# Distance attention: two spans of eight, and half a unit's weights made on VectorE

## The chip, the cores and the metric

The kernel runs on one core of a Trainium2 chip. The metric is the device time of one execution in microseconds. The kernel before has a median of 2718.05 us over 3 runs (2712.32 to 2721.19).

## The reference

Two pre-norm transformer layers on x of shape (1, 2048, 128). The change touches the first attention alone, which weighs by distance:

```python
HEADS = 16; DIMS = [64, 64, 64, 64]; EPS = 0.0001; P_POW = 2
P = X @ W_in + b_in                       # split in Q, K, V, G per head, 64 wide each
W = jnp.power(EPS + _cdist(Q, K), -P_POW) # _cdist = sqrt(max(|q|^2 + |k|^2 - 2 q.k, 0))
W = W / (EPS + jnp.sum(W, axis=-1, keepdims=True))
A = jnp.einsum('hbts,hbse->hbte', W, V)
H = G * A                                 # then heads side by side, @ W_out + b_out
```

So each weight is (1e-4 + d) to the power -2, for 16 heads x 2048 queries x 2048 keys. An FP4 feed-forward, a causal attention and a Fourier feed-forward follow and are the same in both kernels.

## The kernel before

The heads go in 8 pairs, the queries in 4 blocks of 512. A *step* s is one pair and one block, 32 steps in all. A step has 16 *units* c, one for each tile of 128 keys; a unit's weights are a tile of 128 keys x 1024 columns, 512 queries of the first head and 512 of the second. The tiles lie in a ring of 24 in SBUF (`weights`).

Each unit passes through this line:
- TensorE (L543, L544) makes the negated half of the squared distance in `scores`, a PSUM tile with two places. It may start unit g when VectorE has clipped unit g - 2.
- VectorE (`clip`, L757) multiplies by -2, clips at 0 and writes the ring. It waits until the unit that had this place, 24 before, has been mixed and summed.
- ScalarE works in batches of 16 units (`BATCHES`). It loads the table set of Sqrt (L598), takes the roots in place over 8, 4 and 4 units (`ROOTS`, L604), each as soon as its units are clipped, then loads the set of Ln and Exp (L605) and makes exp(-2 ln(d + 1e-4)) with a Ln (L611) and an Exp (L613) for each *span* of 4, 4 and 8 units (`SPANS`). The first step goes in batches of 4, 4 and 8. The last batch has its own spans (`LAST_SPANS`).
- GpSimd (L651, L655) adds the 16 units of a step into `sums`, one at a time, in 15 instructions.
- TensorE mixes a unit with the values (`mix`, L559) 23 units behind the scores.

Beside the units of step s TensorE runs *pieces* at set units: K at c = 0, NK at 2, D at 4, Q at 6, NQ at 9, G at 11, O at 13, V at 14. K, Q and V are projections for later steps, NK and NQ the norms. D (`total`, L487) sums over the keys what GpSimd has added for step s - 2, and so waits for the last sum of that step. VectorE then makes the denominator (L765), inverts it in four reciprocals of 128 columns (`invert`, L772, at c = 5, 6, 9 and 11), and applies it and the gate at c = 12 (L777, L780), which O waits for. Each engine's order is written out in loops over s and c; the engines meet at semaphores. From step 29 on VectorE also quantises the FP4 weights of the next stage in small instructions (`quantise`, L846 to L864), which have their tiles in SBUF.

Of the kernel before, what the change touches and what calls it, by code (L numbers as in the profile page):

```python
# [12 lines left out]
ALU = mybir.AluOpType  # L13
# [3 lines left out]
P = 128  # L17
# [5 lines left out]
QB = 512  # L23
# [77 lines left out]
def distance_attention(nc, ctx, x, xnT, constants, x_in, pairs_in, pairs_out, table_in, k_store, fp4_in, fp4_out, next_moments):  # L101
# [12 lines left out]
    def sem(name):  # L114
        return ctx.enter_context(nc.semaphore(f"da_{name}"))

    EPS = 1e-4
    STEPS = PAIRS * BLOCKS
# [4 lines left out]
    ROOTS = {4: (4,), 8: (4, 4), 16: (8, 4, 4)}  # L123
    BATCHES = (4, 4, 8) + (16,) * (STEPS - 1)
    PIECE = 4
    SPANS = {4: (4,), 8: (4, 4), 16: (4, 4, 8)}
    LAST_SPANS = (4, 4, 4, 2, 2)

    head_w = sb("head_w", [P, 2, PW])
    table = sb("table", [P, PAIR_TABLE])  # L130
# [31 lines left out]
    rooted = sem("rooted")  # L162
    logged = sem("logged")
    weighed = sem("weighed")
    mixing = sem("mixing")
    summed = sem("summed")
    side_full = [sem("side_full0"), sem("side_full1")]
# [82 lines left out]
    LAST_SUM_FREE = TOTAL - RING + LAST_SUM + 2 - 8  # L250
    last_sum = weights[:, LAST_SUM, :]
    last_stats_of = weights[:, LAST_SUM + 1, 0:6 * TILES].rearrange("p (t s) -> p t s", s=6)

    def weights_there(u):

        if u >= TOTAL - PIECE:
            return u + 2 if u % 2 == 0 else None
        return u + PIECE if u % PIECE == 0 else None
# [181 lines left out]
    def _(pe):  # L440
# [106 lines left out]
        def mix(u):  # L547
            t, c = divmod(u, UNITS)
            p, j = divmod(t, BLOCKS)
            if weights_there(u):  # L550
                pe.wait_ge(weighed, weights_there(u))
            if c == 0 and t >= 2:
                pe.wait_ge(scaled_done, t - 1)
            if j == 0 and c % 4 == 0:
                bank, n = bank_of(("V", p, c // 4))
                pe.wait_ge(side_free[bank], n + 1)
            for half in range(2):
                rows = slice(half * DH, (half + 1) * DH)
                last = pe.matmul(mixed[rows, t % 2, :], values[:, p % 2, c, rows],  # L559
                                 weights[:, u % RING, half * QB:(half + 1) * QB],  # L560
                                 start=c == 0, stop=c == UNITS - 1)
            last.then_inc(mixing, 1)
# [22 lines left out]
    @block.scalar  # L585
    def _(act):
        act.preload_act_table_set(SQRT_SET)
        for b in range(BLOCKS):
            act.wait_ge(have_moments, 4 * b + 4)
            act.activation(std[:, 4 * b:4 * b + 4], moments[:, 4 * b:4 * b + 4, 1], ACT.Sqrt,  # L590
                           bias=ln_eps).then_inc(have_std, 1)
            act.wait_ge(have_flipped, 4 * b + 4)
            act.activation(xnT[:, b * QB:(b + 1) * QB], mixed[:, b % 2, :], ACT.Copy).then_inc(have_xnT, 1)
        act.wait_ge(primed, 1)
        spans = first = 0
        for batch in BATCHES:
            if first:
                act.preload_act_table_set(SQRT_SET)  # L598
            u = first
            for root in ROOTS[batch]:  # L600
                w = weights[:, u % RING:u % RING + root, :]
                u += root
                act.wait_ge(clipped, u)
                act.activation(w, w, ACT.Sqrt).then_inc(rooted, root)  # L604
            act.preload_act_table_set(LOG_EXP_SET)  # L605
            for span in LAST_SPANS if first + batch == TOTAL else SPANS[batch]:
                w = weights[:, first % RING:first % RING + span, :]
                first += span
                spans += 1
                act.wait_ge(rooted, first)  # L610
                act.activation(w, w, ACT.Ln, bias=eps[:, 0:1]).then_inc(logged, 1)  # L611
                act.wait_ge(logged, spans)
                act.activation(w, w, ACT.Exp, scale=-2.0).then_inc(weighed, span)  # L613
        bank, n = bank_of(("D", LAST))
        o_bank, o_n = bank_of(("O", LAST - 1))
        act.wait_ge(side_full[bank], n + 1)
        act.wait_ge(side_full[o_bank], o_n + 1)
        act.activation(scaled[:, :], side[:, bank, :], ACT.Ln, bias=eps[:, 0:1]).then_inc(last_logged, 1)
        act.wait_ge(last_logged, 1)
        act.activation(scaled[:, :], scaled[:, :], ACT.Exp, scale=-1.0).then_inc(last_inverted, 1)  # L620

    @block.gpsimd
    def _(pool):
        def add_row(b):
            if b == 0:
                pool.wait_ge(loaded_c, 16 * len(constants))
            pool.wait_ge(have_rows, 4 * b + 4)
            rows = x[:, 4 * b:4 * b + 4, :]
            pool.tensor_tensor(rows, rows, bias_rows[:, 0, :].unsqueeze(1).broadcast_to([P, 4, E]),
                               ALU.add).then_inc(row_added, 1)  # L630

        pool.memset(k_both[DH:P, 0, 1, :].bitcast(F32), 0.0)
        pool.memset(q_low[DH:P, :, 0, :].bitcast(F32), 0.0).then_inc(zeroed, 1)
        pool.wait_ge(zeroed, 1)
        pool.memset(k_both[0:DH, 1, 1, :].bitcast(F32), 0.0)
        pool.memset(q_low[0:DH, :, 1, :].bitcast(F32), 0.0).then_inc(zeroed, 1)
        pool.wait_ge(zeroed, 2)
        pool.memset(ones[:, :], 1.0)
        pool.memset(eps[:, :], EPS).then_inc(primed, 1)
        for u in range(POOL_UNITS):  # L640
            t, c = divmod(u, UNITS)
            total = sums[:, t % 2, :]
            if weights_there(u):
                pool.wait_ge(weighed, weights_there(u))
            if t == 1 and c % 4 == 0:
                add_row(c // 4)
            if c == 1:
                if t >= 2:
                    bank, n = bank_of(("D", t - 2))
                    pool.wait_ge(side_full[bank], n + 1)  # L650
                pool.tensor_tensor(total, weights[:, (u - 1) % RING, :], weights[:, u % RING, :],  # L651
                                   ALU.add).then_inc(summed, 2)
            elif c >= 2:
                pool.wait_ge(summed, u)
                pool.tensor_tensor(total, total, weights[:, u % RING, :], ALU.add).then_inc(summed, 1)  # L655

    @block.vector
    def _(dve):
# [39 lines left out]
        def keys_high(p, b):  # L698
            out, _ = wait_full(("K", p, b))
            wait_moved(("K", p, b))  # L700
            dve.tensor_scalar(full[:, :], out, bias(p, OFF_BK), None, ALU.add).then_inc(k_copied, 1)
            dve.tensor_scalar(top[:, :], out, bias(p, OFF_BK), None, ALU.add).then_inc(k_rounded, 1)
# [47 lines left out]
        def clip(g):  # L750
            dve.wait_ge(scored, g + 1)
            if g == SCRATCH_FROM:
                dve.wait_ge(q_loaded[0], 16 * Q_MOVES)
            if g >= RING:
                dve.wait_ge(mixing, g - RING + 1)
                dve.wait_ge(summed, g - RING + 1)
            dve.tensor_scalar(weights[:, g % RING, :], scores[:, g % 2, :], -2.0, 0.0,  # L757
                              ALU.mult, ALU.max).then_inc(clipped, 1)

        def denominator(t):  # L760
            out, free = wait_full(("D", t))
# [130 lines left out]
        for s in range(STEPS + 2):  # L892
            pieces = pieces_of(s)
            for c in range(UNITS):
                if s < STEPS:
                    clip(s * UNITS + c)
                kind, *at = pieces.get(c - 2, (None,))
                if kind == "Q":
                    queries_rest(*at)
                kind, *at = pieces.get(c - 1, (None,))  # L900
                if kind == "K":
                    keys_rest(*at)
                elif kind == "Q":
                    queries_high(*at)
                elif kind == "NK":
                    rank_four(("NK", *at), add_k, keep_k)
                elif kind == "NQ":
                    rank_four(("NQ", *at), add_q, keep_q)
                elif kind == "V":
                    value(*at)  # L910
                kind, *at = pieces.get(c, (None,))
                if kind == "K":
                    keys_high(*at)
                if s == FP4_STEP and c >= 9 or FP4_STEP < s < STEPS and c not in (4, 10, 12, 14):
                    quantise_some(1)
                if 2 <= s <= STEPS:
                    if c == 4:
                        denominator(s - 2)
                    if c in INVERT_AT:
                        invert(s - 2, INVERT_AT.index(c))  # L920
                    if c == 12:
                        apply_gate(s - 2)
                    if c == 14:
                        add_out(s - 2)
# [1219 lines left out]
```

## Time and profile before

| | before |
|---|---|
| median of 3 runs | 2718.05 us |
| profiled execution: time, span | 2718.41 us, 2716.7 us |
| TensorE busy | 2432.6 us (90%) |
| ScalarE busy | 1892.3 us (70%) |
| VectorE busy | 1840.7 us (68%) |
| GpSimd busy | 1823.3 us (67%) |
| mean granted TensorE clock | 0.945 |

The shares are means over all stages. The distance attention takes the first 1530 us or so of the span, and the engines' shares there differ from those of the later stages, so the slices and the timelines say more than the table.

### The profile page before, as it was taken

How to read it: one execution, taken by the hardware profiler on the slowest of the kernel's cores; microseconds unless marked ns; L12 is line 12 of the kernel's file. 1: busy time of each engine (PE TensorE's matmuls, PEld its weight loads, DVE VectorE, ACT ScalarE, POOL GpSimd, SP SyncE). 2: the span in 40 equal slices, each digit the busy share in tenths (PEclk: the TensorE clock that was granted, in tenths of full speed). 3: DMA queues.
4: the chain of work that ended last, by engine and by line, in shares of the span. 5: the costliest groups of instructions: out<-in, count | busy, mean ns of one | idle time of the engine just before them, and what ended most of it. 6: DMA issues, size and time to landing. Idle time of an engine off the chain costs nothing. (4 is left out here: it accounts for less than half of the span.)

```text
span 2716.7 us, 28342 instructions
## 1 busy us (share of the span) xinstructions
PE 2432.6 (90%) x9604; PEld 1161.5 (43%) x9604; DVE 1840.7 (68%) x2816; ACT 1892.3 (70%) x1259; POOL 1823.3 (67%) x933
## 2 busy tenths in 40 slices
PE   5899989999999898989897675889999999999997
PEld 3443434343434343433333252445555555555453
DVE  7777777777777777777587673666666666666552
ACT  4799999999999999999999531233433343434342
POOL 1487777777777777787888422356767576666674
PEclk8999999999999999999999786899999999999997
DMA  4221131221211312212110003322121222122200
GB/s 102 51 76 48 42 83 38 52 72 38 75 48 42 83 36 54 72 38 67 28 32 9 8 20 76 71 64 60 42 66 47 66 53 56 46 59 48 55 16 21
DMA packets 87170, 139.91 MB, mean 52 GB/s; under 512 B 15106, under 2 KB 22658, under 8 KB 87026
## 3 DMA queue, kind: packets, MB, share of 16 engines
q1 hardware_dynamic: 87026, 138.09, 20.6%
q8 instruction: 78, 1.28, 0.2%
q14 instruction: 66, 0.54, 0.1%
HBM read 34.60 MB, written 24.07 MB: 22 GB/s over the span
## 5 line engine op out<-in xcount | busy, mean ns | idle before, releaser
L655 POOL TENSOR_TENSOR da_sums<-da_sums,da_weights 128x1024 f32<-128x1024 f32 x442 | 1060.0, 2398 | 172.6 <-ACT da_weights L613 136.6
L757 DVE TENSOR_SCALAR da_weights<-da_scores 128x1024 f32<-128x1024 f32 x512 | 623.7, 1219 | 216.0 <-PE da_scores L544 213.7
L1733 ACT ACTIVATE ca_weights<-ca_scores 128x512 f32<-128x512 f32 (+3 forms) x640 | 307.4, 532 | 581.0 <-PE ca_scores L1691 569.4
L1847 POOL TENSOR_TENSOR ca_sums<-ca_sums,ca_weights 128x1024 f32<-128x1024 f32 (+3 forms) x264 | 521.1, 1974 | 110.9 <-ACT ca_weights L1733 94.2
L559 PE MATMUL da_mixed<-da_weights,da_values 128*64 128x512 f32 x2048 | 559.6, 628 | 3.8 <-ACT da_weights L613 3.7
L543 PE MATMUL da_scores<-da_q_high,da_k_both 128*128 128x512 f32 x1024 | 514.2, 502 | 12.5 <-DVE da_weights L757 6.6
L611 ACT ACTIVATE da_weights<-da_weights,da_eps 128x4096 f32<-128x4096 f32 (+2 forms) x99 | 465.6, 4703 | 0.4
L613 ACT ACTIVATE da_weights<-da_weights 128x4096 f32<-128x4096 f32 (+2 forms) x99 | 457.8, 4624 | 9.4 <-ACT da_weights L611 0.4
L604 ACT ACTIVATE da_weights<-da_weights 128x4096 f32<-128x4096 f32 (+1 forms) x97 | 450.6, 4705 | 16.1 <-DVE da_weights L757 15.7
L544 PE MATMUL da_scores<-da_q_low,da_k_both 128*128 128x512 f32 x1024 | 415.0, 405 | 0.0
L543 PEld LDWEIGHTS da_scores<-da_q_high,da_k_both 128*128 128x128 f32 x1024 | 199.1, 194 | 328.1 <-issue 250.0
L1905 DVE TENSOR_REDUCE ca_maxima<-ca_found 128x1 f32<-128x512 f32 x384 | 252.5, 686 | 92.0 <-PE ca_found L1618 89.4
L1706 PE MATMUL ca_mixed<-ca_weights,ca_values 128*64 128x512 f32 (+3 forms) x1280 | 307.7, 559 | 6.2 <-POOL ca_weights L1825 3.4
L1618 PE MATMUL ca_found<-ca_k_both,ca_q_high 128*128 128x512 f32 (+3 forms) x640 | 249.6, 452 | 25.2 <-DMA ca_q_high<-ca_top 17.8
L1689 PE MATMUL ca_scores<-ca_q_high,ca_k_both 128*128 128x512 f32 (+3 forms) x640 | 252.7, 399 | 13.4 <-DMA ca_q_low<-ca_aux 13.4
L1691 PE MATMUL ca_scores<-ca_q_low,ca_k_both 128*128 128x512 f32 (+3 forms) x640 | 233.2, 369 | 0.0
L544 PEld LDWEIGHTS da_scores<-da_q_low,da_k_both 128*128 128x128 f32 x1024 | 200.6, 196 | 61.0 <-issue 36.3
L651 POOL TENSOR_TENSOR da_sums<-da_weights 128x1024 f32<-128x1024 f32 x32 | 76.3, 2385 | 177.2 <-issue 130.0
L559 PEld LDWEIGHTS da_mixed<-da_weights,da_values 128*64 128x64 f32 x2048 | 104.9, 137 | 202.9 <-issue 197.3
L1618 PEld LDWEIGHTS ca_found<-ca_k_both,ca_q_high 128*128 128x128 f32 x640 | 116.9, 195 | 162.6 <-DVE ca_maxima L1905 66.1
L1844 POOL TENSOR_TENSOR ca_sums<-ca_weights 128x1024 f32<-128x1024 f32 x24 | 57.1, 2379 | 188.0 <-ACT ca_weights L1733 151.8
L1594 PE MATMUL ca_side<-xnT,ca_head_w 128*128 128x512 f32 x256 | 141.3, 650 | 27.4 <-DVE ca_outputs L1916 14.6
(189 smaller groups left out, 2553.1 us busy)
## 6 DMA issues: line engine op xcount, KB each, us to landing
ca_k_both<-ca_top SPq DMA_DIRECT2D x128, 128.0 KB, 2.4
ca_q_high<-ca_top SPq DMA_DIRECT2D x128, 128.0 KB, 2.4
da_q_high<-da_top SPq DMA_DIRECT2D x124, 128.0 KB
k_store<-da_top SPq DMA_DIRECT2D x112, 128.0 KB
da_k_both<-k_store SPq DMA_DIRECT2D x28, 512.0 KB
ca_k_both<-ca_rest SPq DMA_DIRECT2D x64, 128.0 KB, 2.4
ca_q_low<-ca_rest SPq DMA_DIRECT2D x64, 128.0 KB, 2.4
da_q_low<-da_rest SPq DMA_DIRECT2D x62, 128.0 KB
```

Of the source, the lines that this page charges most:

```text
L543: pe.matmul(out, k_both[:, half, 0, keys], q_high[:, s % 2, half, :], start=True, stop=False)
L544: last = pe.matmul(out, k_both[:, half, 1, keys], q_low[:, s % 2, half, :], start=False, stop=True)
L559: last = pe.matmul(mixed[rows, t % 2, :], values[:, p % 2, c, rows], weights[:, u % RING, half * QB:(half + 1) * QB], start=c == 0, stop=c ...
L604: act.activation(w, w, ACT.Sqrt).then_inc(rooted, root)
L611: act.activation(w, w, ACT.Ln, bias=eps[:, 0:1]).then_inc(logged, 1)
L613: act.activation(w, w, ACT.Exp, scale=-2.0).then_inc(weighed, span)
L655: pool.tensor_tensor(total, total, weights[:, u % RING, :], ALU.add).then_inc(summed, 1)
L757: dve.tensor_scalar(weights[:, g % RING, :], scores[:, g % 2, :], -2.0, 0.0, ALU.mult, ALU.max).then_inc(clipped, 1)
L1618: pe.matmul(out[:, 0:many * P], q_high[:, t % SLOTS, h, i * P:(i + 1) * P], k_both[:, p % 2, h, 0, at * P:(at + many) * P], start=True, st ...
L1706: last = pe.matmul(mixed[rows, c0:QB], values[:, p % 2, u, rows], weights[:, g % RING, h, c0:QB], start=u == 0, stop=u == 4 * j + 3)
L1733: act.activation(weights[:, g % RING, h, c0:QB], scores[:, k % BANKS, c0:QB], ACT.Exp, scale=SCALE).then_inc(weighed, 1)
L1847: pool.tensor_tensor(total, total, new, ALU.add).then_inc(summed, 1)
```

## The change

Three things change in the distance attention.
- Batches of 16 have spans of 8 and 8 units in place of 4, 4 and 8. This holds for all such batches but the last.
- In the 27 steps t = 1 to 27 the Ln and Exp of the second span leave out the last 512 columns, which are the second head's weights of the step's last unit.
- VectorE makes these weights from the root: an add of 1e-4, four reciprocals of 128 columns, and a product of the tile with itself. They stand in its order of step t + 1: the add at c = 9, two reciprocals at 13, one at 14, one at 15; the product comes at c = 2 of step t + 2. GpSimd's last sum and TensorE's mixing of that unit wait for the product too.

```diff
-    SPANS = {4: (4,), 8: (4, 4), 16: (4, 4, 8)}
+    SPANS = {4: (4,), 8: (4, 4), 16: (8, 8)}
     LAST_SPANS = (4, 4, 4, 2, 2)
+    HALVED = range(1, STEPS - 4)
...
+    def half_of(u):
+
+        t, c = divmod(u, UNITS)
+        return t - HALVED[0] + 1 if c == UNITS - 1 and t in HALVED else None
...
+            if half_of(u):
+                pe.wait_ge(halved, half_of(u))
...
-                w = weights[:, first % RING:first % RING + span, :]
+                w = weights[:, first % RING:first % RING + span, :].rearrange("p s q -> p (s q)")
                 first += span
+                if half_of(first - 1):
+                    w = w[:, 0:span * 2 * QB - QB]
...
+            if half_of(u):
+                pool.wait_ge(halved, half_of(u))
...
+        def half(t, part):
+
+            u = (t + 1) * UNITS - 1
+            w = weights[:, u % RING, QB:2 * QB]
+            if part == 0:
+                dve.wait_ge(rooted, u + 1)
+                dve.tensor_scalar(w, w, EPS, None, ALU.add).then_inc(half_chain, 1)
+            elif part < 5:
+                dve.wait_ge(half_chain, 5 * (t - HALVED[0]) + 1)
+                cols = w[:, (part - 1) * P:part * P]
+                dve.reciprocal(cols, cols).then_inc(half_chain, 1)
+            else:
+                dve.wait_ge(half_chain, 5 * (t - HALVED[0]) + 5)
+                dve.tensor_tensor(w, w, w, ALU.mult).then_inc(halved, 1)
...
+                if s - 1 in HALVED:
+                    for part in {9: (0,), 13: (1, 2), 14: (3,), 15: (4,)}.get(c, ()):
+                        half(s - 1, part)
+                if s - 2 in HALVED and c == 2:
+                    half(s - 2, 5)
```

## Rows read from the trace of the kernel before

**Rows 1.** The page, busy tenths of ScalarE in 40 slices of the span.
```profile
ACT  4799999999999999999999531233433343434342
```

**Rows 2.** Timeline of ScalarE in one step: start us, us, instruction.
```profile
623.95 3.71 ACT L611 ACTIVATE da_weights<-da_weights,da_eps 128x4096 f32<-128x4096 f32 x1
...
638.59 7.12 ACT L611 ACTIVATE da_weights<-da_weights,da_eps 128x8192 f32<-128x8192 f32 x1
645.80 7.04 ACT L613 ACTIVATE da_weights<-da_weights 128x8192 f32<-128x8192 f32 x1
...
654.15 14.07 ACT L604 ACTIVATE da_weights<-da_weights 128x8192 f32<-128x8192 f32 x3
...
669.53 3.71 ACT L611 ACTIVATE da_weights<-da_weights,da_eps 128x4096 f32<-128x4096 f32 x1
```

**Rows 3.** Who waited for whom in the whole run: us, times, longest.
```profile
PE da_side L487 <- POOL da_sums L655: 102.1, 29, 12.4
...
ACT da_weights L604 <- DVE da_weights L757: 15.7, 4, 8.6
```

**Rows 4.** Timeline of GpSimd in the same step, in brackets the idle time before.
```profile
607.34 19.71 POOL L655 TENSOR_TENSOR da_sums<-da_sums,da_weights 128x1024 f32<-128x1024 f32 x8 [4.12 <-ACT da_weights L613]
631.50 2.38 POOL L651 TENSOR_TENSOR da_sums<-da_weights 128x1024 f32<-128x1024 f32 x1 [4.44 <-issue]
633.96 14.77 POOL L655 TENSOR_TENSOR da_sums<-da_sums,da_weights 128x1024 f32<-128x1024 f32 x6
```

**Rows 5.** Prices by group, by line (min/median/max ns) and by timeline.
```profile
L772 DVE RECIPROCAL da_scaled<-da_scaled 128x128 f32<-128x128 f32 x124 | 116.4, 940 | 0.0
...
L1087 DVE TENSOR_TENSOR ff_level<-ff_level,ff_offset 128x512 f32<-128x512 f32 x4 | 2.7, 682 | 0.0
...
L862 DVE TENSOR_TENSOR da_values<-da_values,da_fp_offset x3: 1743/2128/2498, 1394.3 to 1465.5; 88x512 f32<-88x512 f32 x2, 128x352 f32<-128x352 f32 x1
...
L655 POOL TENSOR_TENSOR da_sums<-da_sums,da_weights x8: 2349/2675/2732, 1382.2 to 1401.1; 128x1024 f32<-128x1024 f32 x8
...
1443.87 2.12 DVE L848 TENSOR_SCALAR da_fp_scale<-da_fp_peak 128x22 f32<-128x22 f32 x1
...
1443.58 2.38 POOL L655 TENSOR_TENSOR da_sums<-da_sums,da_weights 128x1024 f32<-128x1024 f32 x1
```

**Rows 6.** Timeline of VectorE: clips of c = 10, 15, 3, 15; the gate's end.
```profile
644.61 1.22 DVE L757 TENSOR_SCALAR da_weights<-da_scores 128x1024 f32<-128x1024 f32 x1 [0.28 <-PE da_scores L544]
...
651.68 0.75 DVE L780 SCALAR_TENSOR_TENSOR da_scaled<-da_side,da_head_o,da_scaled 128x512 f32<-128x512 f32 x1
...
657.96 1.22 DVE L757 TENSOR_SCALAR da_weights<-da_scores 128x1024 f32<-128x1024 f32 x1 [1.21 <-PE da_scores L544]
...
668.21 1.22 DVE L757 TENSOR_SCALAR da_weights<-da_scores 128x1024 f32<-128x1024 f32 x1 [1.06 <-PE da_scores L544]
...
700.75 1.22 DVE L757 TENSOR_SCALAR da_weights<-da_scores 128x1024 f32<-128x1024 f32 x1 [1.21 <-PE da_scores L544]
```

**Rows 7.** Busy us by engine in two windows; then granted clock, DMA share, GB/s.
```profile
620.00:666.00 46.00, 43.22 (x157) 18.15 (x155) 32.88 (x38) 45.66 (x12) 36.22 (x16) 0.93 0.15 34
666.00:712.00 46.00, 44.56 (x171) 19.20 (x169) 35.94 (x40) 45.67 (x12) 36.20 (x16) 1.00 0.22 53
```

**Rows 8.** Timeline of TensorE: five of 27 D pieces, and an O piece.
```profile
173.39 1.98 PE L487 MATMUL da_side<-da_sums,da_ones 128*64 128x512 f32 x4 [2.84 <-POOL da_sums L655]
...
627.20 1.98 PE L487 MATMUL da_side<-da_sums,da_ones 128*64 128x512 f32 x4 [2.78 <-POOL da_sums L655]
...
652.81 1.16 PE L498 MATMUL da_side<-da_head_o,da_scaled 128*128 128x128 f32 x8
...
672.75 1.08 PE L487 MATMUL da_side<-da_sums,da_ones 128*64 128x512 f32 x4 [1.44 <-POOL da_sums L655]
...
718.30 1.72 PE L487 MATMUL da_side<-da_sums,da_ones 128*64 128x512 f32 x4 [4.20 <-POOL da_sums L655]
...
1356.42 1.97 PE L487 MATMUL da_side<-da_sums,da_ones 128*64 128x512 f32 x4 [6.74 <-POOL da_sums L655]
```

More of the change, by code:

```diff
@@ L164, in distance_attention @@
     weighed = sem("weighed")
+    half_chain = sem("half_chain")
+    halved = sem("halved")
     mixing = sem("mixing")
```

## The prediction

> **What bounds the kernel now.** I read the page by slices first. ScalarE is full from the third to the twenty-second slice, which is the distance attention, and at three to five tenths in the rest [rows 1]. The change lies in that stage alone, so I took one step of it apart. On ScalarE's timeline the Ln of one batch starts at 623.95 us and that of the next at 669.53: a step is 45.58 us, and in it ScalarE goes from one instruction to the next without a hole; its Sqrts waited for VectorE's clips in four places of the whole run, 15.7 us in all [rows 2, 3]. TensorE, although it looks as full, has slack: once a step it stands in front of the "D" piece until GpSimd has added the step's weights, 102.1 us over 29 times [rows 3]. GpSimd is not the bound either: it waits for ScalarE's Exp before each of its two runs of sums, 4.4 us before the run shown [rows 4]. So the chain is ScalarE's weights, GpSimd's sums, the D piece, the next scores and clips, ScalarE's Sqrt, and the loop is closed with slack everywhere but on ScalarE.
>
> **ScalarE's work, the gain.** (a) Spans (4, 4, 8) become (8, 8). Two spans of four take 638.59 - 623.95 = 14.64 us; the span of eight, Ln to the end of Exp, takes 645.80 + 7.04 - 638.59 = 14.25 [rows 2]. That saves 0.39 us in each of the 30 batches of sixteen that aren't the last: 11.7 us. (b) In 27 steps the last 512 columns leave ScalarE's Ln and Exp. The slope of Ln is (7.12 - 3.71) us / 4096 = 0.833 ns a column, so 0.43 us for 512; the Exp of eight units is only 0.08 us shorter than the Ln, and I take the same slope for it [rows 2]. Together 0.85 us a step, 23.1 us over 27. If ScalarE goes on without a hole the step is 45.58 - 0.39 - 0.85 = 44.35 us (rounded) and the kernel 34.8 us shorter.
>
> **VectorE's work, added beside it.** Four reciprocals of 128x128 are 4 x 0.94 = 3.8 us; it is the instruction that the kernel already has, and it kept its 0.94 us beside GpSimd [rows 5]. The add has no row of its size. Its own work lies between next to nothing and half of a 1024-column clip, 0.61 us [rows 6]; I take 0.5. But the rows show a wait inside it: a 22-column add on a tile in SBUF took 2.12 us, and it ended at 1445.99 us, when GpSimd's sum ended, at 1443.58 + 2.38 = 1445.96 [rows 5]. GpSimd is summing at c = 9, so the add waits 0 to 2.4 us more; I take 1.0, a little under the half of a sum. So 1.5, bounds 0.1 and 3.0. The square has both inputs in SBUF. Such an instruction is 0.68 us when nothing else reads and 1.74 to 2.50 us beside GpSimd's sums, and it stretches them from 2.39 to 2.68 us at the median of a run with six such instructions [rows 5]. I take 1.75 for the square, bounds 0.68 and 2.5, and 0.6 us of delay to GpSimd a step for both (bounds 0 and 1). Sum: 3.8 + 1.5 + 1.75 = 7.0 us a step. VectorE is busy 32.9 and 35.9 us in two neighbouring windows of 46, which is 34.1 a step of 45.58 [rows 7]; 41.1 of 44.35 still fits, but only just, and what counts is where it is late.
>
> The Trainium skill (SBUF — State Buffer, Who interferes with whom) says that a VectorE instruction with two SBUF inputs which starts second is fully blocked until GpSimd's ends. For the add the rows agree; for two inputs the trace speaks against it, since the quickest of them took 1.74 us, where a wait for an end would at times be short and leave 0.68; so the row is preferred [rows 5]. By that page the square would take up to 2.39 + 0.68 = 3.07 us; the estimate of the gain would move by 27 x 0.1 us at the mean, and nothing in the sum hangs on it.
>
> **Where VectorE is late.** At c = 9 the clip of c = 10 had 0.28 us of idle time ahead of it [rows 6]; the add of 1.5 moves it 1.2 us later. It is handed on through the NQ work; a hole at c = 12 takes, by my reading of the timeline, 0.4 of it, and 0.8 us is left for the gate. O on TensorE waits for the gate, which ended at 651.68 + 0.75 = 652.43 us where O began at 652.81 [rows 6, 8]: 0.4 us of room, so TensorE loses 0.4. Two reciprocals at c = 13 and one at c = 14 eat the holes there; the clip of c = 15, which had 1.21 us of idle time [rows 6], comes 0.8 us later. With the add at 3.0 us it is 2.3. The fourth is mostly taken in by the holes at c = 0, the square by the hole of 1.06 us ahead of the clip of c = 3 [rows 6]; what is left falls into TensorE's stand before D. What is queued behind the waiting add is the clips, and TensorE may run two units ahead of them, some 5 us, so nothing more is stopped.
>
> **What the spans of eight delay.** GpSimd got the first four units 7.5 us after the Ln began (631.50 - 623.95) and gets eight after 14.35. Seven instructions take 633.96 + 14.77 - 631.50 = 17.2 us, the second run of eight 19.7 [rows 4], D starts 0.15 later, and 0.6 is the contention: 14.35 + 17.3 + 19.7 + 0.15 + 0.6 = 52.1, less one step of 44.35 is 7.8 us after the next Ln begins. Before it was 627.20 - 623.95 = 3.25 [rows 2, 8]. D, and with it every later score and clip, stands 4.5 us later against ScalarE. The third Sqrt of the batch needs the clip of c = 15. It starts 14.26 (first span) + 13.4 (short second span) + 1.3 (table) + 10.45 (first two Sqrts: 14.07 - 3.6) = 39.4 us after the Ln began, so the clip must be through 39.4 - 7.8 = 31.6 us after D starts. It was 657.96 + 1.22 - 627.20 = 32.0 us after a slow D, and 700.75 + 1.22 - 672.75 = 29.2 after a quick one [rows 6, 8]. With 0.8 more: 32.8 and 30.0. After a quick D ScalarE still doesn't wait (1.6 us of room); after a slow one it waits 1.2. An add of 3.0 us makes that 0 and 2.7.
>
> **How often D is slow.** D's four matmuls take 1.08 us or, right behind the stand, 1.98; the windows around show a granted clock of 1.00 and 0.93, that is the level of 2.4 GHz throughout or 1.2 GHz for a part, which begins after TensorE has stood [rows 7, 8]. Of the 27 D pieces between 173.39 and 1356.42 us 11 took 1.94 us or more [rows 8]. TensorE's stand gets shorter: mean 102.1 / 29 = 3.5 us, less 1.2 (shorter step), less 0.4. I can't read from a row whether the clock then falls less often; if just as often, ScalarE waits 11 x 1.2 = 13 us, if never 0. I take 7 times: 8 us.
>
> **What is free.** The Ln and Exp read the same columns in one stretch. Mixing of unit 0 at c = 7 finds its weights some 0.6 us before it comes after a quick D; without that room it would wait in a part that has 1.6 to spare. The square is done at about 39.5 us after D starts (42.2 if slow), GpSimd's last sum wants it at 42.1. In steps 28 to 31 the pair has no K and V pieces, and the FP4 work on VectorE stays where it was. The last batch keeps its spans: GpSimd is done with batch 30 before the first weights of it. DMAs, POOL's and SP's queues are not touched.
>
> **Sum.** The profiled execution has a span of 2716.7 and a time of 2718.4 us, 0.4 over the median of 2718.05. 2718.05 - 34.8 + 8 = 2691.
>
> **Rivals.**
> - *The slack is gone (waiting Sqrts in every step).* If the clock falls in two steps of three, ScalarE waits 18 x 1.2 = 22 us, and the time is 2705; if the add takes 3.0 us each time, 11 x 2.7 = 30 us, and the time is 2713; I put 2708. For it speaks the room of 1.6 us, against it that where the add meets the sums drifts from step to step, so that it hardly waits its longest each time.
> - *No effect.* The bound is the loop D to D over TensorE and VectorE. Without its stand it runs 718.30 - 672.75 - 4.20 = 41.4 us behind a quick D and 672.75 - 627.20 - 1.44 = 44.1 behind a slow one [rows 8]; with 0.4 to 1.6 more, and each D slow, it would be 44.5 to 45.7, against 45.58 before. At 44.5 that is the forecast's own time, at 45.7 it is 27 x 0.1 = 3 us over the time before; where the add waits long the centre is 2716. Against it: no two neighbours among the 27 were both at 1.94 us or more.
> - *VectorE becomes the bound and it is slower.* Its 34.1 us a step plus 3.8 + 3.0 + 2.5 is 43.4, plus the idle time around D that no order takes away (it stands while TensorE does D and the next scores, an estimate of 2 us from D's 1.08 and as much again) 45.4, and with a slow D each time, 0.9 more for D itself and some 0.4 for the scores, 46.7. That is 27 x 1.1 = 30 us more, less 1 for the three batches that only change their spans: 2747. It decides from the point at which add and square together take over 4.4 us a step. For it speaks the stretch of both beside GpSimd's sums, against it that 1.5 + 1.75 = 3.25 is well under 4.4.
> - *More than the forecast.* No wait anywhere and the clock high in all steps: 2683. I count it to the forecast.
>
> **Chances.** Forecast with 2683 to 2700: 0.70. Slack gone, 2700 to 2714: 0.14. No effect: 0.08. Slower: 0.08. A measurement of this kernel tells 0.3%, some 8 us, from no change. Faster by more than that: 0.70 + 0.11 of the second case = 0.81; within it 0.03 + 0.08 = 0.11; slower 0.08. Range 2681 to 2709, from the full gain with the scatter of the runs to the greater part of the second case.
>
> **What the profile would show.** Right: D pieces 44.3 to 44.5 us apart after a quick D, ScalarE's 7680-column Ln at 6.7 us, Sqrts with waits of about 1 us in some steps and nowhere else, D some 4.5 us later against the Ln, the add at 0.5 to 2.9 us and ending with a sum's end, the square near 1.75 us. Wrong: a wait of VectorE's clips for the sums at c = 8, GpSimd's last sum waiting for the square, Sqrts that wait in each step, or D steps of 45 us and more.

## The result, and the profile after

The changed kernel takes 2690.77 us at the median of 4 runs (2687.78 to 2692.42); the kernel before, run beside it, 2719.62 (4 runs). The ratio is 0.9892 with an interval of 0.9876 to 0.9908, that is 1.1% faster. The forecast was 2691.

The page of the changed kernel, with busy time, span share and instructions by engine, and ScalarE's slices:

```profile
span 2686.1 us, 28441 instructions
...
PE 2422.8 (90%) x9604; PEld 1158.6 (43%) x9604; DVE 1996.3 (74%) x2978; ACT 1858.9 (69%) x1199; POOL 1832.9 (68%) x933
...
ACT  4799999999999999999999421233343443434343
```

VectorE went up by 156 us and ScalarE down by 33; the span went down by 30.6. That ScalarE's saving and the span's go together, and VectorE's rise does not show, is the first reading. ScalarE's timeline of one step, against [rows 2], shows the two spans of eight and the next Ln:

```profile
612.45 7.14 ACT L623 ACTIVATE da_weights<-da_weights,da_eps 128x8192 f32<-128x8192 f32 x1
619.67 7.04 ACT L625 ACTIVATE da_weights<-da_weights 128x8192 f32<-128x8192 f32 x1
626.61 6.69 ACT L623 ACTIVATE da_weights<-da_weights,da_eps 128x7680 f32<-128x7680 f32 x1
633.39 6.62 ACT L625 ACTIVATE da_weights<-da_weights 128x7680 f32<-128x7680 f32 x1
640.03 1.28 ACT L608 ACT_TABLE_LOAD   x1
641.33 14.06 ACT L614 ACTIVATE da_weights<-da_weights 128x8192 f32<-128x8192 f32 x3
...
656.70 7.14 ACT L623 ACTIVATE da_weights<-da_weights,da_eps 128x8192 f32<-128x8192 f32 x1
```

From Ln to Ln it is 656.70 - 612.45 = 44.25 us, where it was 45.58. GpSimd's and TensorE's timelines, against [rows 4] and [rows 8]:

```profile
626.84 2.38 POOL L665 TENSOR_TENSOR da_sums<-da_weights 128x1024 f32<-128x1024 f32 x1 [6.71 <-issue]
629.31 32.27 POOL L669 TENSOR_TENSOR da_sums<-da_sums,da_weights 128x1024 f32<-128x1024 f32 x13
662.21 2.37 POOL L669 TENSOR_TENSOR da_sums<-da_sums,da_weights 128x1024 f32<-128x1024 f32 x1 [0.63 <-DVE da_weights L787]
```

```profile
620.27 1.08 PE L495 MATMUL da_side<-da_sums,da_ones 128*64 128x512 f32 x4 [2.62 <-POOL da_sums L669]
...
664.72 1.08 PE L495 MATMUL da_side<-da_sums,da_ones 128*64 128x512 f32 x4 [1.18 <-POOL da_sums L669]
```

GpSimd now stands once a step, 6.7 us, and then sums without a hole, but for 0.63 us in which it waits for the square. It waits for the square seven times in the whole run, 7.2 us in all. D starts 620.27 - 612.45 = 7.82 us after the Ln. TensorE still stands before D, for less time. Who waited for whom, against [rows 3]:

```profile
PE da_side L495 <- POOL da_sums L669: 82.7, 29, 9.2
...
ACT da_weights L614 <- DVE da_weights L771: 22.2, 8, 8.6
```

The Sqrts have four waits more than before, 6.4 us in all. These are the four, in brackets the wait:

```profile
209.22 3.62 ACT L614 ACTIVATE da_weights<-da_weights 128x4096 f32<-128x4096 f32 x1 [4.23 <-DVE da_weights L771]
...
962.03 3.63 ACT L614 ACTIVATE da_weights<-da_weights 128x4096 f32<-128x4096 f32 x1 [0.39 <-DVE da_weights L771]
1050.89 3.63 ACT L614 ACTIVATE da_weights<-da_weights 128x4096 f32<-128x4096 f32 x1 [0.25 <-DVE da_weights L771]
1363.29 3.63 ACT L614 ACTIVATE da_weights<-da_weights 128x4096 f32<-128x4096 f32 x1 [1.52 <-DVE da_weights L771]
```

What VectorE's new instructions take, by group (busy us, mean ns) and by line (min/median/max ns), against [rows 5]:

```profile
L784 DVE RECIPROCAL da_weights<-da_weights 128x128 f32<-128x128 f32 x108 | 98.1, 930 | 0.0
L787 DVE TENSOR_TENSOR da_weights<-da_weights 128x512 f32<-128x512 f32 x27 | 58.2, 2156 | 0.0
...
L780 DVE TENSOR_SCALAR da_weights<-da_weights 128x512 f32<-128x512 f32 x27 | 27.7, 1026 | 0.0
...
L780 DVE TENSOR_SCALAR da_weights<-da_weights x27: 496/784/1912, 142.7 to 1301.0; 128x512 f32<-128x512 f32 x27
...
L787 DVE TENSOR_TENSOR da_weights<-da_weights x27: 684/2233/2890, 166.5 to 1322.2; 128x512 f32<-128x512 f32 x27
```

The longer the square, the nearer it started to the beginning of a sum. This pair is from one step:

```profile
659.25 2.88 DVE L787 TENSOR_TENSOR da_weights<-da_weights 128x512 f32<-128x512 f32 x1
...
659.18 2.39 POOL L669 TENSOR_TENSOR da_sums<-da_sums,da_weights 128x1024 f32<-128x1024 f32 x1
```

The sum ended at 661.57, the square at 662.13, 0.56 us later: it did next to nothing until the sum was through. So it is with 24 of the 27 squares, which ended 0.55 to 0.56 us after the end of the sum that they had started in, whether they took 1.29 or 2.89 us; one, at 570.73 us, started 0.02 us after a sum and took 0.68; the other two started while GpSimd stood. All 27 adds ended 0.28 us after the end of such a sum.

### The profile page after: what moved, and what is told of

It is laid out like the page before. It is cut to its first block and busy times, and to the rows that moved or that the text cites. A ratio compares the mean times of both kernels' runs of the same rounds, so it can differ in the third digit from the quotient of the medians.

```text
span 2686.1 us, 28441 instructions
## 1 busy us (share of the span) xinstructions
PE 2422.8 (90%) x9604; PEld 1158.6 (43%) x9604; DVE 1996.3 (74%) x2978; ACT 1858.9 (69%) x1199; POOL 1832.9 (68%) x933
## 5 line engine op out<-in xcount | busy, mean ns | idle before, releaser
L623 ACT ACTIVATE da_weights<-da_weights,da_eps 128x8192 f32<-128x8192 f32 (+2 forms) x69 | 445.9, 6462 | 0.4
L625 ACT ACTIVATE da_weights<-da_weights 128x8192 f32<-128x8192 f32 (+2 forms) x69 | 440.1, 6378 | 6.6 <-ACT da_weights L623 0.4
L1652 PE MATMUL ca_found<-ca_k_both,ca_q_high 128*128 128x512 f32 (+3 forms) x640 | 249.6, 451 | 24.1 <-DMA ca_q_high<-ca_top 16.9
```

What stands on the lines that cost most here:

```text
L1652: pe.matmul(out[:, 0:many * P], q_high[:, t % SLOTS, h, i * P:(i + 1) * P], k_both[:, p % 2, h, 0, at * P:(at + many) * P], start=True, st ...
```

## The experiments

All are timed in five rounds against the kernel before: the first four below together (before: 2720.49 us at the median), the other four together (2718.68).

**The spans alone.**

```diff
-    HALVED = range(1, STEPS - 4)
+    HALVED = range(0)
```

> The spans (8, 8) alone; VectorE makes no weights. My theory: ScalarE's unbroken work sets the step. In the changed kernel a span of eight takes 14.16 us to the next Ln, so a step without the half is 45.58 - 0.48 = 45.10 us, 30 batches give 14.5 us, and the one wait of some 4 us in front of a Sqrt near 205 us stays, since it comes from the later weights of the second step: 2719.6 - 14.5 + 4 = 2709 us. D stands behind the Ln by some 7 us instead of 3.3. Rival (the late sums cost as much as the spans save, by Sqrts that wait in steps with a slow D): 2719 us, with waits of 0.5 us a step or more. I also look at how many D pieces are slow: if the shorter stand is what keeps the clock up, the stand here (some 3.5 us) leaves about as many slow ones as before, 11 of 27; if it is something of the later D itself, few are slow as in the changed kernel.

Measured: 2709.64 us, ratio 0.9960 (0.9947 to 0.9974). The forecast of my theory was 2709. The wait in front of the Sqrt is there, at 208.99 us, but is 1.63 us and not some 4. The next Sqrt that waits is at 1428 us, 1.22 us. The late sums don't cost what the spans save; the rival is out. Of the 27 D pieces from 177.62 us on, 7 took 1.94 us or more, against 11 of 27 before; TensorE stands 2.2 or 3.2 us before most of them. So 7 lies between the 11 of the kernel before and the 5 of the changed one, and decides for neither of my two readings. The granted clock of the whole execution was 0.943 to 0.948, as in the kernel before (0.942 to 0.947); with VectorE's half alone, below, it was 0.949 to 0.951. The later D by itself didn't raise it.

**VectorE's half alone.**

```diff
-    SPANS = {4: (4,), 8: (4, 4), 16: (8, 8)}
+    SPANS = {4: (4,), 8: (4, 4), 16: (4, 4, 8)}
```

> VectorE's half alone, with the old spans (4, 4, 8). My theory: ScalarE's unbroken work sets the step, 45.58 - 0.85 = 44.73 us, 27 steps give 23.0 us, no Sqrt waits that did not wait before, since D is as early as before: 2719.6 - 23 = 2696.6 us. Together with spans_only that must add up to the change: -10.5 and -23, that is -33.5 against the -29 measured. Rival (VectorE's seven us make its clips and so the Sqrts late, so that part of the gain goes): 2705 us and more, with waits in front of the Sqrts.

Measured: 2696.37 us, ratio 0.9911 (0.9897 to 0.9924); the forecast was 2696.6. The Sqrts have the waits of the kernel before and no others:

```profile
ACT da_weights L614 <- DVE da_weights L771: 15.6, 4, 8.6
```

So VectorE's six new instructions in each step made no Sqrt wait here. The two parts bring 10.9 and 24.1 us, 35.0 together; the change brings 28.9 against the kernel before that ran beside it. Of the 6.4 us of new Sqrt waits in the change the spans alone have 2.8 and the half alone none, so 3.6 come only with the two together. That is a part of the 6.1 us that are missing; the rest can't be told from the scatter, since the interval of each is some 4 us wide to either side.

**The second step's batch on its old spans.**

```diff
-            for span in LAST_SPANS if first + batch == TOTAL else SPANS[batch]:
+            for span in LAST_SPANS if first + batch == TOTAL else (4, 4, 8) if first == UNITS else SPANS[batch]:
```

> The changed kernel, but the batch of the second step keeps its spans (4, 4, 8), at a price of 0.5 us. The changed kernel has one wait of 4.2 us in front of the Sqrt at 209 us. My theory: it comes from GpSimd, which in the second step has four rows of biases to add as well and gets its first weights 6.7 us later; the D piece behind it was 6.9 us late, and its step's clips with it. With the old spans in this batch the wait goes and the time is 2690.8 - 4.2 + 0.5 = 2687 us. Rival (the wait moves to the next step, or is VectorE's own lateness): 2690 to 2691 us, a wait of 2 us or more in the first steps.

Measured: 2689.33 us, ratio 0.9886 (0.9870 to 0.9901). The wait of 4.23 us is gone, so it needs the late weights of the second step. They aren't all of it: with the same late weights and nothing of the half on VectorE it was 1.63 us (the spans alone). That GpSimd's four rows of biases have a part in it was argued, and no run takes them away. From 250 to 1227 us seven small waits have come, 0.21 to 0.40 us, where the changed kernel had two:

```profile
ACT da_weights L614 <- DVE da_weights L771: 2.1, 7, 0.4
```

(waits of ScalarE between 200 and 1300 us.) Against 4.2 us less it has 1.4 us of small waits more and 0.5 us for the spans, so some 2.3 us should be left. The medians differ by 1.4, which is within what the measurement scatters, and the traced execution is even longer than that of the changed kernel (span 2689.7 against 2686.1 us). Neither number of the two theories is confirmed or excluded by the time; that the wait goes with the old spans is settled.

**Two reciprocals more on VectorE in each step.** They work on a tile that nobody reads.

```diff
+        dve.memset(fp4_offset[:, 0:2 * P].bitcast(F32), 1.0).then_inc(spared, 1)
...
+                if s - 1 in HALVED and c in (6, 7):
+                    dve.wait_ge(spared, 2 * (s - 1 - HALVED[0]) + (c - 6) + 1)
+                    dve.reciprocal(fp4_offset[:, 0:2 * P].bitcast(F32), fp4_offset[:, 0:2 * P].bitcast(F32)).then_inc(spared, 1)
```

> The changed kernel with two further reciprocals of 128x128 on a tile that nobody reads, at c = 6 and 7 of each of the 27 steps: 1.88 us more of VectorE's time a step. My theory: VectorE has that much idle time at these places (1.15 and 0.91 us ahead of the clips there after a quick D), its 41.5 us grow to 43.4 of 44.25, and the step stays ScalarE's: 2691 to 2694 us, with a few more waits in front of the Sqrts. Rival (VectorE is the bound already, or all but the bound): 0.5 us a step or more comes through, 2704 us at least, D pieces 44.8 us apart.

Measured: 2688.81 us, ratio 0.9884 (0.9869 to 0.9899). They cost nothing. D now comes every 44.25 us, quick each time from 307 to 1237 us, after a stand of 1.2 us in nearly all steps:

```profile
617.22 1.08 PE L496 MATMUL da_side<-da_sums,da_ones 128*64 128x512 f32 x4 [1.15 <-POOL da_sums L670]
661.47 1.08 PE L496 MATMUL da_side<-da_sums,da_ones 128*64 128x512 f32 x4 [1.18 <-POOL da_sums L670]
```

One and the same window of the kernel before, product512 (below), the changed kernel and this one, in this order. Behind the length of the window stand the busy us of PE, PEld, DVE, ACT and POOL; the last three numbers are granted clock, DMA share and GB/s:

```profile
400.00:1282.00 882.00, 823.55 (x3050) 352.83 (x3049) 653.19 (x716) 875.56 (x213) 692.13 (x290) 0.97 0.21 53
```

```profile
400.00:1282.00 882.00, 844.58 (x3147) 361.51 (x3146) 741.51 (x833) 876.44 (x180) 713.40 (x299) 0.97 0.22 56
```

```profile
400.00:1282.00 882.00, 834.54 (x3154) 358.60 (x3152) 785.58 (x855) 876.61 (x180) 719.94 (x299) 0.99 0.22 56
```

```profile
400.00:1282.00 882.00, 825.07 (x3146) 353.45 (x3144) 853.47 (x892) 877.17 (x181) 717.72 (x300) 1.00 0.22 56
```

VectorE is busy 653, 742, 786 and 853 of the 882 us; ScalarE 876 or 877 in each. In the last three the step is the same, and the clock goes 0.97, 0.99, 1.00. It isn't one execution each: over the whole span the clock was 0.943 to 0.947 in the four of product512, 0.950 to 0.952 in the four of the changed kernel and 0.954 to 0.959 in the four of this one. With more on VectorE, TensorE's own way from D to D takes longer and its stand before D gets shorter: in the run with the two reciprocals it is 1.2 us in nearly all steps, in the others 2.6 to 3.2 us or, behind a step in which the clock had fallen, 1.4 us and less. I found no fall behind a stand of 1.2 us; behind one of 3 us the clock fell at times and at times not, so the length of the stand alone doesn't decide it. Nor does VectorE's load: in the same window the changed kernel with the second step on old spans had 0.98 at 783 us, and the run with four reciprocals more, below, 0.99 at 842 us. The three runs also differ in where VectorE's instructions stand, so that the load keeps the clock up is the likely reading and not shown apart from that.

**Four more.** The same with c in (5, 6, 7, 11).

> The changed kernel with four further reciprocals of 128x128 on a tile that nobody reads, at c = 5, 6, 7 and 11 of each of the 27 steps. With two of them VectorE was busy 853 of 882 us, that is 42.8 of 44.25 us a step, and nothing came through. My theory: VectorE becomes the bound where its work and the 1 us or so that it must stand around D pass ScalarE's 44.25: 42.8 + 1.8 + 1.0 = 45.6 us, 27 x 1.35 = 36 us more, 2725 us, within 2710 to 2735; D's stand at GpSimd nearly gone. Rival (the bound of the forecast's rival, which put the point much lower, is simply not there; the work hides elsewhere): 2692 us or less.

Measured: 2707.96 us, ratio 0.9959 (0.9946 to 0.9971), 17 us over the changed kernel. In the same window VectorE is busy 841.69 us and ScalarE falls to 865.91, and its Sqrts wait in nearly every step, 0.4 us, and 2.0 us in every sixth or so:

```profile
748.62 3.62 ACT L615 ACTIVATE da_weights<-da_weights 128x4096 f32<-128x4096 f32 x1 [0.42 <-DVE da_weights L772]
793.40 3.62 ACT L615 ACTIVATE da_weights<-da_weights 128x4096 f32<-128x4096 f32 x1 [0.42 <-DVE da_weights L772]
839.72 3.63 ACT L615 ACTIVATE da_weights<-da_weights 128x4096 f32<-128x4096 f32 x1 [1.96 <-DVE da_weights L772]
```

The measured time is 17 us under my forecast of 2725 and below its range: the mean step from D at 357.05 to D at 1300.26 is 943.2 / 21 = 44.91 us, not 45.6. The two further instructions didn't add their full 1.8 us to VectorE, because the add and the square fell into better phases (means 1.68 and 1.71 us, against 2.11 and 2.67 with two). Twelve steps of this run and twelve of the run with two show how much:

```profile
581.92:1121.30 539.38, 504.76 (x1899) 215.29 (x1897) 515.93 (x565) 529.21 (x109) 431.36 (x180) 0.99 0.22 56
```

```profile
573.00:1104.00 531.00, 497.75 (x1897) 213.34 (x1897) 516.43 (x541) 528.10 (x109) 430.48 (x180) 1.00 0.23 57
```

VectorE is busy 43.0 us a step in both, and yet this step is 0.7 us longer. So it isn't the sum of VectorE's work that bounds here. What the trace shows is a clip that comes late: the clip of c = 15 ends 31.9 to 32.3 us after D in most steps and 33.8 in every sixth or so, where it was 30.9 with two, and the Sqrt waits for it. Which of the two new places does it, c = 5 or c = 11, was not run apart. That work on VectorE can become the limit is shown; the sum that I made of it was wrong, and the size off by half.

**The product first, where GpSimd stands.**

```diff
-                dve.tensor_scalar(w, w, EPS, None, ALU.add).then_inc(half_chain, 1)
+                dve.scalar_tensor_tensor(w, w, 2 * EPS, w, ALU.add, ALU.mult).then_inc(half_chain, 1)
...
-                dve.tensor_tensor(w, w, w, ALU.mult).then_inc(halved, 1)
...
-                    for part in {9: (0,), 13: (1, 2), 14: (3,), 15: (4,)}.get(c, ()):
+                    for part in {5: (0,), 13: (1, 2), 14: (3,), 15: (4,)}.get(c, ()):
```

> The same 512 columns on VectorE by another order: first (d + 2e-4) d in one instruction with two SBUF inputs at c = 5, while GpSimd stands between its two runs of sums, then the four reciprocals at 13, 13, 14 and 15; no add at c = 9, no product at c = 2. It equals (d + 1e-4)^2 less 1e-8. My theory: the instruction takes 0.75 us there against 2.1 and 2.2 for the add and the square beside the sums, VectorE's work falls by some 3.5 us a step, and the step stays ScalarE's 44.25 us: 2688 to 2691 us, as before, with the wait of 4.2 us at the third step still there. The Trainium skill (SBUF — State Buffer, Who interferes with whom) gives the same 0.7 us here, and up to 3.07 for the square in the changed kernel. Rival (contention is part of the step): 2680 us or less.

Measured: 2691.54 us, ratio 0.9899 (0.9886 to 0.9913): the same as the changed kernel. The one instruction in place of two is 0.68 us in nearly all steps, though it reads two inputs from SBUF:

```profile
L780 DVE SCALAR_TENSOR_TENSOR da_weights<-da_weights x27: 679/681/2843, 132.4 to 1289.1; 128x512 f32<-128x512 f32 x27
```

VectorE has 44 us less to do in the window of 882 (2.2 us a step), and nothing comes of it: contention is no part of the step. What the instruction costs depends on its place: two inputs from SBUF took 0.68 us where GpSimd stood.

**768 columns on VectorE.** The product stands first, as in the run above; six reciprocals at c = 6, 7, 13, 13, 14, 15, and the second step's batch on old spans.

```diff
-            w = weights[:, u % RING, QB:2 * QB]
+            w = weights[:, u % RING, 2 * QB - 6 * P:2 * QB]
...
-                    w = w[:, 0:span * 2 * QB - QB]
+                    w = w[:, 0:span * 2 * QB - 6 * P]
```

> As product512, but with the last 768 columns on VectorE (six reciprocals, at c = 6, 7, 13, 13, 14 and 15), and the batch of the second step on its old spans. My theory: ScalarE's work sets the step, 44.25 - 0.43 = 43.82 us, so 27 x 0.43 = 11.5 us less than the 2689.3 of the changed kernel with that batch on old spans: 2678 us. VectorE: 34.1 + 0.9 + 5.6 = 40.6 us, under the 42.8 that cost nothing. Rival (the Sqrt of the last four units waits, since D stands later against the Ln and the room was 0.3 us): the gain is lost to waits, 2685 to 2690 us.

Measured: 2674.63 us, ratio 0.9856 (0.9831 to 0.9880); the forecast was 2678. Two of its five runs were at 2687.5 and 2689.9 us, with a granted clock of 0.943 and 0.942 over the span; the others were at 2673 to 2675 us with 0.955 to 0.956. So 14 us went with a lower clock, more than ScalarE's work alone allows for. No trace shows one of the long ones, and what lowers the clock in them stays open.

**The whole last unit on VectorE.** As the last run, with two more reciprocals at c = 0 and 2.

```diff
-            w = weights[:, u % RING, QB:2 * QB]
+            w = weights[:, u % RING, :]
...
-                if s - 2 in HALVED and c == 2:
-                    half(s - 2, 5)
+                if s - 2 in HALVED and c in (0, 2):
+                    half(s - 2, 7 if c == 0 else 8)
```

> As product768, but the whole last unit, 1024 columns, on VectorE, with two more reciprocals at c = 0 and 2 of the step behind. My theory: ScalarE's work is 43.4 us a step, 2666 us if nothing waits; the third Sqrt now wants the clip of c = 15 some 30.3 us after D starts, which it reached at 31.1 in the changed kernel and by 30 with less work on VectorE, so waits of 0 to 1 us a step: 2666 to 2690, I say 2675. Rival (TensorE's loop or VectorE is the bound at 43.5 to 44 us): the time of product768 or above, with the stand before D at nothing.

Measured: 2666.25 us, ratio 0.9807 (0.9793 to 0.9820). It is the fastest version, 24.5 us ahead of the changed kernel and 1.9% ahead of the one before. The step is 645.85 - 602.45 = 43.40 us, ScalarE's work to the digit, with no wait between 251 and 1292 us:

```profile
602.45 7.14 ACT L623 ACTIVATE da_weights<-da_weights,da_eps 128x8192 f32<-128x8192 f32 x1
...
616.62 6.26 ACT L623 ACTIVATE da_weights<-da_weights,da_eps 128x7168 f32<-128x7168 f32 x1
...
645.85 7.13 ACT L623 ACTIVATE da_weights<-da_weights,da_eps 128x8192 f32<-128x8192 f32 x1
```

My forecast was 2675 us. The Sqrt waits of up to 1 us a step that I allowed for did not come: 2666 was the end of my range that has none. The stand before D is 1.3 us in nearly all steps, and the clock 1.00 over the window from 400 to 1282 us.

## Why the prediction was right, and where it was not

**The bound.** Right and shown: in five versions that have ScalarE's work at 45.1, 44.7, 44.25, 43.8 and 43.4 us a step the time falls with it (2709.6, 2696.4, 2690.8, 2674.6, 2666.3), and two reciprocals more on VectorE, at 97% busy, move nothing. The bound is close to others all the same: with four reciprocals more the Sqrts wait, and two executions with 768 columns lost 14 us at a lower clock.

**The spans, 0.39 us a step.** Too small. It is 0.48: I ended a span of eight where its Exp ends, but the next Ln starts 0.10 us before that (619.67 + 7.04 = 626.71 against 626.61), and the first of the two spans, which took the place of the pair of fours, has another Ln behind it and not the table load. By the trace it is 14.16 us against the pair's 14.64.

**The 512 columns, 0.85 us.** Right: Ln 7.14 to 6.69, Exp 7.04 to 6.62, so 0.87. The unbroken sum was 34.8 us; by the trace it is 27 x 1.33 + 3 x 0.48 = 37.4.

**VectorE's prices.** Reciprocals 0.93 against 0.94. The add 1.03 us at the mean against 1.5, within its bounds and ending 0.28 us after GpSimd's sum each time. The square 2.16 against 1.75 and up to 2.89 against a bound of 2.5. Here I had put the trace's 1.74 us above the rule of the Trainium skill (SBUF — State Buffer, Who interferes with whom), that the later of the two is fully blocked. The rule was the better one for this instruction: 24 of the 27 squares ended 0.55 to 0.56 us after a sum's end, and 2.89 lies under the 3.07 that I had worked out from the page. The time didn't hang on it, because the step is not VectorE's. In sum the new instructions took 6.8 us a step, where I had 7.0, but VectorE's busy time went up by 5.7 only, from 653.19 / 882 x 45.58 = 33.8 to 785.58 / 882 x 44.25 = 39.4 us a step, where I had 41.1. VectorE had more room than I gave it.

**D later against the Ln, 7.8 us.** Measured 7.82. The third Sqrt starts 39.35 us after the Ln where I had 39.4.

**The clip of c = 15, 0.8 us later behind D.** This term was wrong: it is not later at all. These are the clips of c = 15 behind the D at 620.27, at 664.72 and at 930.04 us, and the last of these D pieces:

```profile
650.15 1.23 DVE L771 TENSOR_SCALAR da_weights<-da_scores 128x1024 f32<-128x1024 f32 x1
...
692.71 1.23 DVE L771 TENSOR_SCALAR da_weights<-da_scores 128x1024 f32<-128x1024 f32 x1 [0.23 <-PE da_scores L552]
...
960.71 1.23 DVE L771 TENSOR_SCALAR da_weights<-da_scores 128x1024 f32<-128x1024 f32 x1 [0.25 <-PE da_scores L552]
```

```profile
930.04 1.97 PE L495 MATMUL da_side<-da_sums,da_ones 128*64 128x512 f32 x4 [2.89 <-POOL da_sums L669]
```

The clip ended 29.2 us after the quick D at 664.72 and 31.9 after the slow one at 930.04; before the change it was 29.2 and 32.0, and the forecast was 30.0 and 32.8. VectorE still stood 0.23 and 0.25 us in front of it for TensorE's scores: the hole of 1.21 us ahead of it took in the new work. The room was as I had it: the Sqrt at 962.03 us would have started 0.39 us sooner, 31.6 us after D. So the slow D costs 0.39 us, and the one at 1019.02 us 0.25, and not 1.2.

**GpSimd's last sum and the square.** I had the square done 39.5 us after D and GpSimd wanting it at 42.1, and called a wait there a sign of being wrong. In the step of D at 620.27 us the square ended 41.9 us after D, and the sum waited 0.63 us for it. The square was later than I had it, and this sign came. It cost nothing that shows: with two reciprocals more the sum waited 23 times, 17.2 us in all, and the time was the same.

**How often a slow D, and what it costs.** The forecast took 7 slow D pieces at 1.2 us, 8 us of Sqrt waits. There are 5 slow ones of the 27 from 177.69 us on, and the two waits between 250 and 1360 us are 0.39 and 0.25. TensorE's stand before D got shorter by less than I had it, to 82.7 / 29 = 2.9 us at the mean and not 1.9. The sum of the Sqrt waits, 6.4 us, came out near 8 for another reason, and that is luck: 4.2 of it is step 3 (counted from 0), which I had passed over when I followed the sums of a steady step only, and 1.5 is step 29, where the FP4 work meets the later D; that the FP4 work is its cause was not tested. D's own duration was also a poor mark for the clock. In the step at 620 us D was quick and the scores and the mixing behind it were not; the changed kernel's TensorE, just behind that D:

```profile
622.31 0.63 PE L552 MATMUL da_scores<-da_q_low,da_k_both 128*128 128x512 f32 x1
622.87 1.97 PE L569 MATMUL da_mixed<-da_weights,da_values 128*64 128x512 f32 x4
```

The clip of c = 15 ended at 650.15 + 1.23 = 651.38, 31.1 us after this D, between those of the two other steps and still within the room of 31.6.

**So the total** was 34.8 - 8 = 26.8 us by forecast and 37.4 - 6.4 = 31.0 by the trace of one execution (its span fell by 30.6), 28.9 by the medians. The near agreement of 2691 and 2690.8 is partly luck. Two terms were off by 2.6 and 1.6 us in the same direction, the medians show 2 us less than the trace adds up to, and the forecast started from 2718.05 us, where the kernel before had 2719.62 when it ran beside the changed one. The scatter between runs of the kernel is as large.

**The rivals.** That the slack is gone was wrong for the change. That nothing would happen was wrong. Work on VectorE can become the limit, as the run with four reciprocals more shows, but not at 4.4 us for add and square together: with 4.8 us for them and 1.9 us of further work nothing came through. I had let the clock be low behind each D in that case; in the run with two reciprocals more the opposite was seen, a stand of 1.2 us and a clock of 1.00. And with four more, where the work did come through, it came by a late clip and not by the sum of VectorE's work, which was 43.0 us a step with two and with four.

## What to carry to other kernels

Find the one engine whose instructions follow each other without a hole, price only what leaves it, and start a duration at the next instruction's start, not at its own end. Then look for room on the loop that feeds it, at the first steps and the last as well as in a steady one. An engine's busy share doesn't tell whether it is late: 97% cost nothing here, and 95%, with the same busy time a step, went with a kernel 17 us longer. Once the room is known, spend it: moving twice as many columns as this change did was worth another 24 us, and an instruction that contends for SBUF with GpSimd costs a quarter of its worst (0.68 against 2.89 us) where GpSimd stands.

## What was unexpected of the hardware

- TensorE's granted clock was higher where VectorE had more to do: 0.97, 0.99 and 1.00 in the same window at 742, 786 and 853 us of VectorE's time, with the stand before D down to 1.2 us; it is not strictly so, with 0.99 at 842 us. Up to 1400 us D took 1.6 us or more only behind stands of 1.9 us (at 1300.26 us with four reciprocals more) and longer; behind stands of some 3 us matmuls at the level of 1.2 GHz came only in some steps, and not always in D itself already.
- A VectorE product of 128x512 with both inputs in SBUF took 0.68 us where GpSimd stood and up to 2.89 us beside its sums; 24 of 27 ended 0.55 to 0.56 us after the sum that they had started in. An add of the same size with one input did so too, 0.28 us after it in 27 of 27.
- An Exp and the Ln behind it on ScalarE overlap by some 0.1 us where no table load lies between them (626.71 against 626.61).
